# Turning the states of a gated graph network on TensorE as fp16 parts, with the items in a skewed order

### What does this kernel compute?

```python
h = jnp.maximum(_layernorm(x, axis=-1), 0.0)
A = (adj != 0).astype(x.dtype)
for i in range(3):
    m = jnp.einsum('bnd,de->bne', h, weight[i])
    aggr = jnp.einsum('bst,bsd->btd', A, m)
    gi = aggr @ w_ih.T + b_ih;  gh = h @ w_hh.T + b_hh
    i_r, i_z, i_n = jnp.split(gi, 3, axis=-1);  h_r, h_z, h_n = jnp.split(gh, 3, axis=-1)
    r = sigmoid(i_r + h_r);  z = sigmoid(i_z + h_z);  n = tanh(i_n + r * h_n)
    h = (1.0 - z) * n + z * h
return x + h
```

### What does the change do?

- TensorE turns the state of each item of layers one and two as eight fp16 blocks (four of the high part, four of the low part) into one PSUM bank, three steps after the item, and VectorE copies the bank, 1,024 fp16 columns, to the node parts. The DMA transposes are gone.
- The normalised input of groups 0 to 4 is turned by TensorE (group 0 in fp32). For groups 5 to 15 VectorE turns 32x32 blocks, four DMAs write them to DRAM so that the blocks change places, and one reads them back.
- The last layer isn't turned. The host gives the input a second time with features first, VectorE subtracts from it in PSUM and adds the kept part, and the output is stored with features first; the host turns it.
- The host also gives the weights and biases turned and in two arrays, and the inputs in rows of 2 KB for each partition and group. The kernel's own turns of w_ih, of the message weights and of the biases are gone.
- The items of the three layers are mixed: after the first twelve the order goes (1, g), (2, g-2), (3, g-4). The loop over batches is unrolled.
- The work of the first steps is ordered anew: x is loaded ahead of the rest by its queue, mean and variance of the first groups are on VectorE, the hidden weight rows are scaled on GpSimd.

```diff
+ORDER = ([(1, 0), (1, 1), (1, 2), (1, 3), (2, 0), (2, 1), (1, 4), (2, 2), (3, 0), (1, 5), (2, 3), (3, 1)]
+         + [i for g in range(6, GROUPS) for i in ((1, g), (2, g - 2), (3, g - 4))]
+         + [(2, GROUPS - 2), (2, GROUPS - 1)] + [(3, g) for g in range(GROUPS - 4, GROUPS)])
+ITEMS = len(ORDER)
...
+TURNED_FIRST = range(5)
+BOUNCED = [g for g in range(GROUPS) if g not in TURNED_FIRST]
...
-            def flip(dst, src, done):
-                sp.dma_start_transpose(dst.rearrange("p (b n) -> p b n", n=P), src).then_inc(done, 16)
-
-            def parts0(group, j):
-                sp.wait_ge(s_nodes0, group + 1)
-                for c in (0, 1):
-                    flip(state16[:, 0, j, c, :], nodes16[:, 0, j, c, :], s_parts0[c][j])
-
-            def nodes(it):
-                sp.wait_ge(s_hi[it.layer - 1], it.group + 1)
-                flip(nodes16[:, 1, it.j, 0, :], state16[:, 1, it.j, 0, :], s_nodes[0][it.j])
-                sp.wait_ge(s_lo[it.layer - 1], it.group + 1)
-                flip(nodes16[:, 1, it.j, 1, :], state16[:, 1, it.j, 1, :], s_nodes[1][it.j])
...
+            def write_flipped(g):
+                k = BOUNCED.index(g)
+                sp.wait_ge(s_flip, k + 1)
+                for j in range(GPG):
+                    sp.dma_start(bounce[k].rearrange("(i d) (j x) -> j d i x", i=GPG, j=GPG)[j],
+                                 flipped[j * Q:(j + 1) * Q, k % SLOTS, :].rearrange("d (i x) -> d i x", i=GPG)
+                                 ).then_inc(s_landed[k % SLOTS], 16)
+
+            def read_back(g):
+                k = BOUNCED.index(g)
+                sp.wait_ge(s_landed[k % SLOTS], (k // SLOTS + 1) * GPG * 16)
+                wait_before(sp, s_kept, done(1, g - SLOTS))
+                sp.dma_start(parts[:, 0, g % SLOTS, :], bounce[k]).then_inc(s_back[g % SLOTS], 16)
...
             def turn(it):
-
-                pe.wait_ge(s_state, it.n + 1)
-                wait_before(pe, s_taken, it.group)
-                for b in range(GPG):
-                    cols = slice(b * P, (b + 1) * P)
-                    m = pe.transpose(ps_turn[:, cols], state[:, 1, it.j, cols], ident[:, :])
+                layer, g = it
+                pe.wait_ge(s_lo, splits(it))
+                wait_turn_free(pe, it)
+                for c in (0, 1):
+                    for b in range(GPG):
+                        m = pe.transpose(turned16(c, b), part(layer, g, c)[:, b * P:(b + 1) * P], ident16[:, :])
                 m.then_inc(s_turn, 1)
 
-            def turn_first(j):
-                pe.wait_ge(s_normed, (j + 1) * GPG)
-                if j > 0:
-                    pe.wait_ge(s_parts0[1][j - 1], 16)
-                for b in range(GPG):
-                    cols = slice(b * P, (b + 1) * P)
-                    m = pe.transpose(ps_turn[:, cols], normed[:, j, cols], ident[:, :])
+            def turn_first(g):
+                wait_turn_free(pe, (0, g))
+                if g == 0:
+                    pe.wait_ge(s_normed, GPG)
+                    for b in range(GPG):
+                        cols = slice(b * P, (b + 1) * P)
+                        m = pe.transpose(ps_turn[:, cols], normed[:, 0, cols], ident[:, :])
+                else:
+                    pe.wait_ge(s_nodes0, g + 1)
+                    for c in (0, 1):
+                        for b in range(GPG):
+                            m = pe.transpose(turned16(c, b), node_part(0, g, c)[:, b * P:(b + 1) * P], ident16[:, :])
...
-            def step(st, q, prepare):
-                it, b1, b2, _ = st.back
-                first_use = it is not None and isinstance(it.n, int) and it.n == 0
+            def step(m, back):
+                it, b1, _, b3 = back
                 if it is not None:
                     aggregate(it)
-                    hidden_part_r(it, first_use)
-                    hidden_part_z(it, first_use)
-                    hidden_part_n(it, first_use)
+                    hidden_parts(it)
+                if b3 is not None and b3[0] < LAYERS:
+                    turn(b3)
                 if b1 is not None:
                     input_part_n(b1)
-                if st.first_batch is not None:
-                    turn_first(st.first_batch)
-                if b2 is not None and b2.layer == LAYERS:
-                    turn(b2)
                 if it is not None:
                     input_part_r(it)
+                for g in at_step(TURN0, m):
+                    turn_first(g)
+                if it is not None:
                     input_part_z(it)
 
...
+            def parts0(g):
+                dve.wait_ge(s_turn0, g + 1)
+                wait_before(dve, s_kept, done(1, g - SLOTS))
+                dve.tensor_copy(parts[:, 0, g % SLOTS, :].rearrange("p (j a s) -> p a j s", j=GPG, s=Q),
+                                ps_turn[:, :].bitcast(F16).rearrange("p (a j s) -> p a j s", j=GPG, s=Q)
+                                ).then_inc(s_parts0, 1)
...
             def new_state(it):
-
-                dve.wait_ge(s_fresh, it.n + 1)
-                dve.wait_ge(s_kept, it.n + 1)
-                dve.scalar_tensor_tensor(out=state[:, 1, it.j, :], in0=ps_n[it.parity][:, :], scalar=-H_SCALE,
-                                         in1=kept[:, it.parity, :], op0=ALU.mult, op1=ALU.add).then_inc(s_state, 1)
-
-            def result(it):
-
-                dve.wait_ge(s_turn, it.group + 1)
-                cols = group_columns(it.group)
-                dve.scalar_tensor_tensor(out=x_all[:, cols], in0=ps_turn[:, :], scalar=1.0 / H_SCALE,
-                                         in1=x_all[:, cols], op0=ALU.mult, op1=ALU.add).then_inc(s_taken, 1)
-
-            def step(st, q, prepare):
-                it, b1, b2, b3 = st.back
+                layer, g = it
+                n = AT[it]
+                dve.wait_ge(s_fresh, n + 1)
+                dve.wait_ge(s_kept, n + 1)
+                if layer < LAYERS:
+                    wait_before(dve, s_kept, done(layer + 1, g - SLOTS))
+                    dve.scalar_tensor_tensor(out=state[:, layer, g % SLOTS, :], in0=ps_n[n % 2][:, :], scalar=-H_SCALE,
+                                             in1=kept[:, n % 2, :], op0=ALU.mult, op1=ALU.add).then_inc(s_state, 1)
+                else:
+
+                    dve.wait_ge(s_with_x, g + 1)
+                    wait_before(dve, s_store[g % SLOTS], g // SLOTS * 16)
+                    dve.scalar_tensor_tensor(out=result[:, g % SLOTS, :], in0=kept[:, n % 2, :], scalar=1.0 / H_SCALE,
+                                             in1=ps_n[n % 2][:, :], op0=ALU.mult, op1=ALU.add).then_inc(s_state, 1)
+
+            def with_x(it):
+                _, g = it
+                bank = ps_n[AT[it] % 2]
+                dve.wait_ge(s_fresh, AT[it] + 1)
+                dve.wait_ge(s_xt[g % SLOTS], (g // SLOTS + 1) * 16)
+                dve.tensor_tensor(bank[:, :], x_turned[:, g % SLOTS, :], bank[:, :], ALU.subtract).then_inc(s_with_x, 1)
+
+            def turned_nodes(it):
+                layer, g = it
+                dve.wait_ge(s_turn, splits(it))
+                wait_before(dve, s_agg, done(layer + 1, g - SLOTS))
+                dve.tensor_copy(nodes[:, layer, g % SLOTS, :], ps_turn[:, :].bitcast(F16)).then_inc(s_nodes, 1)
+
+            def flip(g):
+
+                k = BOUNCED.index(g)
+                dve.wait_ge(s_nodes0, g + 1)
+                wait_before(dve, s_landed[k % SLOTS], k // SLOTS * GPG * 16)
+                dve.transpose(flipped[:, k % SLOTS, :].rearrange("p (i a s) -> p i a s", i=GPG, s=Q),
+                              nodes[:, 0, g % SLOTS, :].rearrange("p (a i d) -> p i a d", i=GPG, d=Q)).then_inc(s_flip, 1)
+
+            def step(m, back):
+                it, b1, b2, b3 = back
                 if b2 is not None:
+                    if b2[0] == LAYERS:
+                        with_x(b2)
                     new_state(b2)
                 if b1 is not None:
                     reset_part(b1)
                 if it is not None:
                     u_lo(it)
-                if b3 is not None and b3.layer == LAYERS:
-                    result(b3)
-                if prepare:
-                    if st.m in STATS_AT:
...
+            def state0(g):
+                wait_parts0(pool, g)
+                wait_before(pool, s_kept, done(1, g - SLOTS))
+                pool.tensor_tensor(columns0(state[:, 0, g % SLOTS, :]), part0(g, 0), part0(g, 1),
+                                   ALU.add).then_inc(s_state0, 1)
...
+    laid_out = {
+
+        "in_x_n": x.reshape(by_group).transpose(2, 0, 1, 3).reshape(P, GROUPS, N),
+        "in_x_f": x.reshape(by_group).transpose(3, 0, 1, 2).reshape(P, GROUPS, N),
+        "in_adj": adj.reshape(by_group).transpose(2, 0, 1, 3).reshape(P, GROUPS, N),
+        "in_w_in": np.concatenate([w_ih.T, weight.transpose(2, 0, 1).reshape(P, LAYERS * P)], axis=1),
+        "in_w_hid": np.concatenate([w_hh.reshape(GATES, P, P).transpose(1, 0, 2).reshape(P, GATES * P),
```

(128 more changed lines are left out.)

662 lines of the change are left out of this document (327 added, 335 removed).

### What does the profiler show before the change?

One profiled execution on the slowest core, in us unless ns is written; L12 is line 12 of the kernel. 1 busy time (PEld: TensorE's weight loads), 2 busy tenths in 40 slices (PEclk: granted clock), 3 DMA queues, 4 the chain that ended last, 5 costly groups with the idle time before them and its releaser, 6 DMA issues.

```text
span 248.4 us, 4703 instructions
## 1 busy us (share of the span) xinstructions
PE 232.6 (94%) x1370; PEld 121.2 (49%) x1370; DVE 178.7 (72%) x380; ACT 183.0 (74%) x316; POOL 160.7 (65%) x185
## 2 busy tenths in 40 slices
PE   7759889999999999999999999999999999999971
PEld 4334345454455554545555545454555554545530
DVE  0985758698877578798866777889677565665754
ACT  3274897888888587988888669899887686867640
POOL 4344787759875758588976586688867656464320
PEclk9986999999999999999999999999999999999997
DMA  7990013464665425545536342335236242423113
GB/s 195 291 282 4 4 37 67 98 141 118 138 127 127 114 59 130 120 125 128 131 107 148 84 95 53 63 63 105 43 75 135 65 106 46 81 45 63 24 55 114
DMA packets 74156, 24.87 MB, mean 100 GB/s; under 512 B 48746, under 2 KB 74096, under 8 KB 74144
## 3 DMA queue, kind: packets, MB, share of 16 engines
q1 hardware_dynamic: 73616, 24.33, 42.8%
q0 software_dynamic: 128, 0.20, 0.3%
q10 hardware_dynamic: 400, 0.20, 0.3%
HBM read 8.98 MB, written 4.19 MB: 53 GB/s over the span
## 4 chain that ended last, share of the span: by engine, by line
PE 86%; DVE 7%; ACT 3%; POOL 1%; issue 1%; DVEq 0%; ACTq 0%; POOLq 0%
PE ps_r L297 8%; PE ps_z L298 8%; PE ps_r L301 8%; PE ps_z L297 8%; PE ps_z L301 8%; PE ps_r L298 8%; PE ps_u L349 4%; PE ps_n L387 4%; PE ps_u L350 4%; PE ps_n L389 4%; PE ps_n L388 4%; PE ps_n L297 4%; PE ps_n L301 4%; PE ps_n L298 4%; PE ps_turn L397 3%; PE ps_turn L306 1%
## 5 line engine op out<-in xcount | busy, mean ns | idle before, releaser
L732 POOL TENSOR_TENSOR kept<-z_sb,state 128x512 f32<-128x512 f32 x48 | 61.0, 1271 | 50.6 <-ACT z_sb L473 44.9
L636 DVE SCALAR_TENSOR_TENSOR ps_n<-z_sb,ps_n 128x512 f32<-128x512 f32 x48 | 33.4, 695 | 48.3 <-ACT ps_n L486 48.1
L486 ACT ACTIVATE ps_n<-ps_n,biases,back_scale 128x512 f32<-128x512 f32 x48 | 36.0, 750 | 38.8 <-PE ps_n L389 38.8
L479 ACT ACTIVATE r_sb<-ps_r,gate_bias,back_scale 128x512 f32<-128x512 f32 x48 | 37.1, 772 | 4.7 <-PE ps_r L301 4.7
L473 ACT ACTIVATE z_sb<-ps_z,gate_bias,back_scale 128x512 f32<-128x512 f32 x48 | 37.1, 773 | 0.0
L737 POOL TENSOR_TENSOR state<-state 128x512 f16<-128x512 f32 x32 | 37.0, 1156 | 0.0
L629 DVE SCALAR_TENSOR_TENSOR ps_n<-ps_n,bhn_scaled,r_sb 128x512 f32<-128x512 f32 x48 | 35.9, 749 | 0.0
L622 DVE SCALAR_TENSOR_TENSOR u<-ps_u,u 128x512 f16<-128x512 f32 x48 | 32.8, 684 | 2.9 <-ACT u L491 1.4
L644 DVE SCALAR_TENSOR_TENSOR state<-ps_n,kept 128x512 f32<-128x512 f32 x48 | 33.2, 691 | 1.6
L457 ACT ACTIVATE normed<-x_all,shift,inv_std 128x128 f32 (+1 forms) x64 | 27.3, 493 | 4.4 <-POOL shift L719 4.4
L349 PE MATMUL ps_u<-adj_one,nodes 128*128 (+1 forms) x192 | 27.1, 222 | 2.6 <-POOL nodes L723 2.0
(11 more groups left out here) (103 smaller groups left out, 484.1 us busy)
## 6 DMA issues: line engine op xcount, KB each, us to landing
x_all<-in_x SPq DMA_DIRECT2D x16, 256.0 KB, 3.9
adj_int<-in_adj SPq DMA_DIRECT2D x16, 256.0 KB, 4.2
out_h<-x_all SPq DMA_DIRECT2D x16, 256.0 KB, 2.3
nodes<-state SPq DMA_TRANSPOSE x64, 2.4
state<-nodes SPq DMA_TRANSPOSE x24, 2.5
wih_rows<-in_L_gnn_w_ih ACTq DMA_DIRECT2D x1, 192.0 KB, 3.8
wl_rows<-in_L_gnn_weight SPq DMA_DIRECT2D x1, 192.0 KB, 3.4
whh_rows<-in_L_gnn_w_hh POOLq DMA_DIRECT2D x1, 192.0 KB, 5.3
```

Of the source, the lines that this page charges most:

```text
L479: act.activation(r_sb[:, :], ps_r[it.parity][:, :], ACT.Sigmoid, bias=gate_bias[:, R:R + 1], scale=back_scale[:, R:R + 1]).then_inc(s_r, 1)
L486: act.activation(bank[:, :], bank[:, :], ACT.Tanh, bias=biases[:, NN:NN + 1], scale=back_scale[:, NN:NN + 1]).then_inc(s_tanh, 1)
L636: dve.scalar_tensor_tensor(out=ps_n[it.parity][:, :], in0=z_sb[:, it.parity, :], scalar=1.0, in1=ps_n[it.parity][:, :], op0=ALU.subtract, ...
L732: pool.tensor_tensor(kept[:, it.parity, :], z_sb[:, it.parity, :], state[:, source(it), it.j, :], ALU.mult).then_inc(s_kept, 1)
```

### How fast was the old version?

| | |
|---|---|
| time, median of 3 runs | 250.64 us (249.53 to 251.09) |
| the profiled execution's own time | 250.35 us |
| its span | 248.4 us |
| TensorE matmuls busy | 232.6 us (94%) |
| VectorE busy | 178.7 us (72%) |
| ScalarE busy | 183.0 us (74%) |
| GpSimd busy | 160.7 us (65%) |
| DMA transposes | 64 of states, 24 of the normalised input |
| mean granted TensorE clock | 0.979 |

### What was predicted before the run?

TensorE was taken to bound the kernel from about 40 us on. Gains of 9.4 us against 7.4 us of added turns gave -2 us, so 248.5 us was predicted, range 242.5 to 255 us.

### Faster or slower?

Slower: a run takes 5.7% more time than it did.

The changed kernel takes 264.69 us (median of 4 runs, 263.34 to 266.51) against 250.63 us of the kernel before in the same comparison. The ratio is 1.0572, with a 95% interval of 1.0492 to 1.0653. The profiled execution has a span of 263.8 us; before it was 248.4 us.

The account below looks back on a forecast made before the run.

Parts of the forecast that it names:

- TensorE's extra 7.4 us for turns: On TensorE's path: 32 new fp16 turns add 14.4 us, 16 fp32 turns taken away save 7.0 us, net +7.4 us.
- gains of 9.4 us: Start -6 us, end -1.4 us and ramp of the first steps another 2 us, together -9.4 us.
- 14.4 us for the new turns: On TensorE: 32 turns of eight 128-column fp16 transposes, priced like eight aggregation products at 0.45 us each, add 14.4 us.
- 7.0 us for the 16 fp32 turns that go: On TensorE: the change takes away 16 last-layer turns of four fp32 transposes, 0.44 us each, saving 7.0 us.
- the 1.4 us of the end: At the end: last turn and its copy leave the chain, last VectorE operation ends near 244.3 us of old timetable, -1.4 us.
- a shorter ramp: In the first steps, slow before: the ramp should shrink by another 2 us.
- The start itself: Before the first step: better input loads, no weight transposes or bias turn bring it from 18.05 to about 12 us, -6 us.
- The risk that was named: VectorE becomes the limit; late low parts hold up TensorE 0.15 us in 48 steps, 7 us; slower by over 1%: chance 0.24.
- The copy was priced at 1.2 us: On VectorE: copying 1,024 fp16 columns from PSUM may take 1.2 us; with other new work, some 56 us added to 178.7 us.

### Why was the prediction wrong?

The prediction was 248.5 us, with a range of 242.5 to 255 us; the kernel takes 264.69 us. The prediction set TensorE's extra 7.4 us for turns against gains of 9.4 us at the start, in the first steps and at the end. The extra was about right; of the gains only 4.0 us at the start came, the first steps got 6.1 us longer instead of 2 us shorter, and 4.9 us of stalls were not foreseen.

**The main cause of the outcome is the place of the turns.** TensorE was the limit already, and the 32 turns of layer states, which the DMA queues had made beside it, are now in its own time. With the DMA transposes put back, and TensorE's turns and VectorE's copies taken out, the kernel took 252.94 us instead of 264.69 us. With TensorE's turns left in, unread, and only the copies taken out, it took 265.10 us. So the turns cost 12.2 us (265.10 - 252.94), and undoing this part alone takes away 11.8 of the 14.1 us that the kernel lost. No cost of the copies shows: from step 10 (72 us) to step 44 the changed kernel took 162.4 us, 162.1 us without the copies and 152.1 us without copies and turns. The prediction had this term, 14.4 us for the new turns less 7.0 us for the 16 fp32 turns that go. A turn measured 0.45 us, and between step 5 and step 44 the 28 turns make 12.6 us, where 12 fp32 turns of 0.44 us had made 5.3 us: net 7.3 us. Outside these steps the term was less exact. Without the turns part of the time went into other waits in the first steps, so that 12.2 us were measured where 14.4 us stood. And the 7.0 us were too much: of the last four fp32 turns one (0.44 us) lay on the chain of waits, two ran while TensorE waited for the gates of the last items, and the last one was counted a second time in the 1.4 us of the end.

**What was missed in the steady part: a stall of 0.33 to 0.41 us two steps after each last-layer item.** The prediction took the last addition of the input off the end of the kernel and did not look at where the additions went: into the loop that gives the ps_n bank back to TensorE. Tanh 0.76, fresh part 0.71, subtraction 0.71 and result 0.70 us with their issue times run from 99.22 to 102.36 us, and that is 0.33 us longer than the products that TensorE has in the meantime (5.11 less 4.78 us). Twelve such steps between 5 and 44, one of them with 0.75 us, make 4.9 us. With the addition one step later these steps took 4.78 us, so the cause is shown. But the loss came back elsewhere: the moved operation, with both inputs in SBUF, took 1.46 us on the mean instead of 0.70 us, seven other steps took 5.32 instead of 4.78 us, and from step 5 to step 44 the run took 186.1 us where the changed kernel took 186.3 us. Its time, 263.02 us, is 1.7 us lower by the last steps alone (27.1 instead of 29.5 us), and not clear of the runs' spread.

**The first steps were to get 2 us shorter and got 6.1 us longer.** This step of the prediction, a shorter ramp, had no row under it and was the largest miss, 8.1 us. The work of the start was put in a new order, in which the statistics of groups 2 and 3 come a step later than before. ScalarE, which takes its queue in order, then waits 1.66 and 1.34 us for a shift, with the z gate behind it. With the statistics of groups 2 to 4 one step earlier the first five steps took 31.4 instead of 34.0 us. TensorE's turn of the next group ahead of the z products was a second wait: put behind them, 32.2 us; both edits together, 30.4 us. These are single traces; the kernels' times, 262.57, 263.32 and 261.56 us against 264.69 us (263.34 to 266.51), have ratios to the kernel before whose intervals overlap the changed kernel's. To the 27.9 us of before 2.5 us stay open. Two turns of states (0.9 us) are in them, and the work of two more groups, whose statistics the mixed order wants within these steps (five groups instead of three); no run took that away. The fp16 form of these turns is not what costs: with fp32 turns as before they took 34.1 us, if at a granted clock of 0.57 from 36 to 40 us, and the kernel 264.36 us. Nor is a lower clock: the run with the later addition, the same program in these steps, had a granted clock of 1.00 from 21 to 44 us, where the changed kernel's fell to 0.78, and also took 34.0 us.

**The start itself was to come 6 us earlier and came 4.0 us earlier** (14.03 instead of 18.05 us). The mechanism was right, the size not: the first normalisation began 2.8 us earlier, but GpSimd still scaled weight rows until 13.36 us, and TensorE turned the last of them from 13.41 us on, just ahead of the first step.

**The end was to gain 1.4 us and lost.** From step 44 on the span has 1.8 us more. The last steps still contain turns and the stall, and the last products of the gate n ran at half the clock, 0.43 us apart, after TensorE had waited 2.6 us for the chain behind the last-layer results:

```profile
256.56 0.61 PE ps_n L375
257.17 0.43 PE ps_n L376
257.60 0.44 PE ps_n L377
...
259.65 0.71 DVE ps_n L664
...
260.54 0.69 DVE result L656
```

With DMA transposes, the later addition and the later turn of the first groups together, the same three products ran at the full clock after a wait of 1.7 us, and the stretch took 26.2 us. That is 1.4 us less than before, but 0.44 us of it is the one fp32 turn that lay on the chain in these steps beside the very last one; about 1.0 us stands against the 1.4 us foreseen:

```profile
240.80 0.39 PE ps_n L384
241.19 0.21 PE ps_n L385
241.41 0.23 PE ps_n L386
```

**The risk that was named, VectorE as the limit at 255.5 us, was right that the kernel could get slower, but not by this mechanism.** The copy was priced at 1.2 us and took 0.67 us, which makes 19 us less for 36 copies. The Trainium skill has a row on this: in "VectorE: DVE Perf Modes", section "The perf-mode tier table", a tensor copy with an operand in PSUM runs at up to twice the plain rate. This trace agrees: 1,024 fp16 columns take 671 ns where an fp32 operation of 512 columns takes 680 ns. VectorE mattered by the place of single operations in its queue, not by its sum.

Put together: the prediction's terms for start, first steps and end came to -9.4 us and measured -4.0 + 6.1 + 1.8 = +3.9 us, the last with its turns in it. The steady part was +11.5 us: 12.6 us of turns, less 5.3 us of those before, 4.9 us of stalls, and 0.6 us less for one wait of the kernel before at step 9. With the three places named above changed (states turned by DMA, addition later, first groups' turn later) the kernel took 249.23 us, a ratio of 0.9995 (0.9973 to 1.0017) to the kernel before: there the start is 3.8 us and the end 1.4 us shorter than before, and the first five steps are 4.7 us longer.

### What carries over to other kernels?

A layout change that other queues make beside the limiting engine costs next to nothing as long as they keep up, as 64 DMA transposes did here but for one wait of 0.5 us; moved onto that engine, it costs its busy time, however cheap one piece is. Before an operation is moved, ask whose buffer is waiting for it: an addition of 0.7 us between two uses of a PSUM bank stopped TensorE, while 21 us of copies elsewhere in the same queue made no difference that could be seen. When the order of a pipeline's first steps is rewritten, compare for each in-order engine what stands ahead of its gate operations, and check that what it needs was begun a step earlier.

### What was not expected of the hardware?

A VectorE operation of 512 fp32 columns with both inputs and its output in SBUF took 0.68 us in the shortest case and 1.68 us in the median of 16; with one input in PSUM such operations took 0.70 us, also where GpSimd worked beside them (VectorE at 101.66 us, GpSimd's operation of 1.28 us at 101.50 us, in the changed kernel). In the run with the input added one step later 12 of the 16 ran beside GpSimd's operation of 1.16 us, and the one at 94.93 us ended 0.54 us after it. GpSimd's next operation, begun at 96.02 us, took 1.60 us. Near the end one that ran beside the last part of another GpSimd operation took 1.16 us, and three beside none took 0.68 us. The Trainium skill has this in "SBUF — State Buffer", section "Who interferes with whom": a VectorE instruction with two SBUF inputs contends with a GpSimd instruction that reads SBUF, and one waits for the other's end. This trace agrees: 1.68 us beside such an instruction, and 0.68 us in the three cases without one.

VectorE read 1,024 fp16 columns from PSUM and wrote them to SBUF in 671 ns, and with a strided output in 689 ns; the turn of 32x32 blocks, SBUF to SBUF, took 1,233 ns for the same number of columns.

A chain of eight 128-column fp16 transposes took 0.45 us on TensorE, as eight fp16 products of the same size do, and four fp32 ones took 0.44 us. In steps full of such turns the granted clock stayed at 1.00 (of 2.4 GHz). It fell in the first steps, after TensorE had stood idle for 1.7 us up to 33.95 us for GpSimd's low part: the granted clock is 0.78 from 32 to 36 us and 0.79 from 36 to 40 us, and the products of 512 columns stood 0.43 us apart (1.2 GHz) until 37.5 us and 0.22 us (2.4 GHz) from 37.8 us on. With the states turned by DMA the same wait of 1.7 us ended at 33.31 us, and the granted clock stayed at 1.00 from 32 to 40 us.
